# Moving the copy of the transposed du from VectorE to ScalarE in a decoder layer on eight cores

### Which function is being tuned?

```python
def step(state, inp):
    u_t, d_t, B_t, C_t = inp
    dA = jnp.exp(d_t[:, :, None] * A[None])
    dB = d_t[:, :, None] * B_t[:, None, :]
    state = dA * state + dB * u_t[:, :, None]
    y_t = jnp.einsum('bn,bdn->bd', C_t, state)
    return (state, y_t)
x0 = jnp.zeros((x.shape[0], D_INNER, D_STATE), u.dtype)
...
_, ys = jax.lax.scan(step, x0, seq_inputs)
```

### What was edited?

The copy of the transposed du from PSUM to the SBUF tile du_t is taken out of VectorE's program, where it stood between the term of step 0 and scan(0). ScalarE makes it instead, after the four exponentials of step 0 and before those of step 1. The semaphores are the same.

```diff
@@ -505,6 +505,8 @@
             act.wait_ge(derived, NEG_A)
             act.wait_ge(delta, 1)
             decays(0)
+            act.wait_ge(dut_ps, 1)
+            nc.scalar.activation(du_t[:, :], p_dut[:, 0:DI], ACT.Copy).then_inc(du_t_ready, 1)
             decays(1)
             act.wait_ge(c0_ps, 1)
             nc.scalar.activation(Cs[:, 0], p_c0[:, 0:K * T], ACT.Copy).then_inc(cs_ready, 1)
@@ -1064,8 +1066,6 @@
                                     du[:, :, :].unsqueeze(2).to_broadcast([P, NH, K, T]),
                                     p_b0[:, 0:K * T].rearrange("p (k t) -> p k t", k=K).unsqueeze(1).to_broadcast(
                                         [P, NH, K, T]), ALU.mult).then_inc(dbu0_ready, 1)
-            dve.wait_ge(dut_ps, 1)
-            nc.vector.tensor_copy(du_t[:, :], p_dut[:, 0:DI]).then_inc(du_t_ready, 1)
 
             def scan(p):
                 dve.wait_ge(decay, p + 1)
```

### What did one profiled run look like?

One profiled execution on the slowest core, in us unless ns is written; L12 is line 12 of the kernel. 1 busy time (PEld: TensorE's weight loads), 2 busy tenths in 40 slices (PEclk: granted clock), 3 DMA queues, 4 the chain that ended last, 5 costly groups with the idle time before them and its releaser, 6 DMA issues.

```text
span 63.9 us, 1316 instructions; the slowest of 8 cores (62.9 to 63.9 us)
## 1 busy us (share of the span) xinstructions
PE 59.1 (93%) x443; PEld 48.1 (75%) x443; DVE 40.0 (63%) x124; ACT 31.6 (49%) x98; POOL 28.5 (45%) x57
## 2 busy tenths in 40 slices
PE   3999999999999999979999999999999999999900
PEld 1378978776898898754868895774699999999900
DVE  4726894999999999687344634263366456654650
ACT  2574479699989960323426641522064443344200
POOL 4693999998959996840000020020006992000000
PEclk9999999999999999999999999999999999999999
DMA  0959998999999933950000000000000000000001
GB/s 0 170 56 221 271 334 168 327 326 225 291 286 304 275 98 53 123 167 0 0 10 0 0 0 0 0 0 0 0 0 10 0 0 0 0 0 0 0 0 41
DMA packets 3674, 6.00 MB, mean 94 GB/s; under 512 B 466, under 2 KB 1236, under 8 KB 3668
## 3 DMA queue, kind: packets, MB, share of 16 engines
q1 hardware_dynamic: 3524, 5.88, 36.2%
q10 hardware_dynamic: 144, 0.05, 0.3%
HBM read 5.86 MB, written 0.07 MB: 93 GB/s over the span
## 4 chain that ended last, share of the span: by engine, by line
PE 89%; DVE 4%; issue 2%; DVEq 0%; POOL 0%; POOLq 0%
PE bank L945 12%; PE bank L598 11%; PE bank L706 10%; PE bank L937 10%; PE bank L713 5%; PE bank L665 4%; PE bank L838 3%; PE bank L858 2%; DVE acc L1179 2%; PE bank L619 2%; PE bank L846 1%; PE bank L634 1%; PE bank L589 1%; PE bank L696 1%; PE bank L769 1%
## 5 line engine op out<-in xcount | busy, mean ns | idle before, releaser
L945 PE MATMUL bank<-x4t,w 128*128 128x128 f32 x64 | 12.2, 278 | 0.0
L937 PE MATMUL bank<-w,hid 128*128 128x128 f32 x64 | 11.9, 276 | 0.0
L576 ACT ACTIVATE hid<-bank,cv 128x128 f32<-128x128 f32 x16 | 5.9, 368 | 10.0 <-PE bank L945 10.0
L945 PEld LDWEIGHTS bank<-x4t,w 128*128 128x128 f32 x64 | 9.6, 192 | 0.4 <-DVE x4t L1166 0.4
L598 PE MATMUL bank<-idle 128*128 128x512 bf16 (+2 forms) x27 | 8.8, 421 | 1.0 <-POOL idle L330 1.0
L1188 DVE TENSOR_SCALAR hid<-bank,cv 128x128 f32<-128x128 f32 x16 | 5.6, 351 | 6.4 <-PE bank L945 6.4
L1076 DVE TENSOR_TENSOR_SCAN hs<-dA,bank 128x512 f32<-128x512 f32 x8 | 9.4, 1211 | 0.1
L937 PEld LDWEIGHTS bank<-w,hid 128*128 128x128 f32 x64 | 9.5, 192 | 0.0
L493 ACT ACTIVATE dA<-bank,negA 128x126 f32<-128x126 f32 x32 | 8.8, 401 | 0.2
L706 PE MATMUL bank<-diag_bn,du_t 128*128 128x256 f32 x28 | 7.3, 389 | 0.0
L706 PEld LDWEIGHTS bank<-diag_bn,du_t 128*128 128x128 f32 x28 | 5.0, 190 | 0.6
(11 more groups left out here) (248 smaller groups left out, 116.3 us busy)
## 6 DMA issues: line engine op xcount, KB each, us to landing
w<-in_W_dram SPq DMA_DIRECT2D x1, 2048.0 KB, 12.9
b2b<-in_b_dram SPq DMA_DIRECT2D x1, 512.0 KB, 6.7
ws<-in_w_self_dram SPq DMA_DIRECT2D x1, 260.0 KB
wm<-in_w_mamba_dram SPq DMA_DIRECT2D x2, 128.0 KB, 4.0
wc<-in_w_cross_dram SPq DMA_DIRECT2D x1, 256.0 KB, 3.9
wm<-in_w_mamba_dram SPq DMA_DIRECT2D x1, 161.0 KB, 4.8
X<-in_x_dram SPq DMA_DIRECT2D x1, 64.0 KB, 2.0
CT<-in_ctx_t_dram SPq DMA_DIRECT2D x1, 64.0 KB, 5.2
```

The source lines that it names most:

```text
L576: nc.scalar.activation(hid[:, f % 8, :], p_hid[f % 4][:, 0:T], ACT.Relu, bias=col("b1", f)).then_inc(hid_even, 1)
L937: nc.tensor.matmul(p_exp[e % 3][:, 0:D], hid[:, f % 8, :], w2[:, f, :], start=(f % FT == 0), stop=(f % FT == FT - 1)).then_inc(exp_ps, 1)
L945: nc.tensor.matmul(p_hid[f % 4][:, 0:T], w1[:, f // FT, (f % FT) * P:(f % FT + 1) * P], x4t[:, :], start=True, stop=True).then_inc(hid_ps, 1)
```

### How long did it take before?

| | before |
|---|---|
| median of 3 runs | 65.67 us (65.63 to 66.0) |
| profiled execution, its own time | 65.61 us |
| span of the slowest core in it | 63.9 us |
| TensorE matmul busy | 59.1 us (93%) |
| VectorE busy | 40.0 us (63%) |
| ScalarE busy | 31.6 us (49%) |
| GpSimd busy | 28.5 us (45%) |
| one scan, mean of 8 | 1.211 us |

### Did it help?

Run time went up by 0.77%.

| | before | after |
|---|---|---|
| median on the same chips, 9 runs each | 65.68 us (65.36 to 66.02) | 66.02 us (65.97 to 66.47) |
| ratio after to before | | 1.0077 (95% interval 1.004 to 1.0114) |
| spans of the eight cores in the profiled execution | 62.9 to 63.9 us | 63.8 to 64.8 us |
| chain of waits, shares of the span | PE 89%, DVE 4% | PE 55%, DVE 21% |

A forecast was written before the change was run, and what follows sets the result against it. The prediction took TensorE to bound the kernel where the change acts; du_t 0.20 us late delays its unbroken chain, so 65.67 + 0.2 = 65.87 us, range 65.65 to 66.2, with chance 0.88 of staying within 1%.

The forecast's parts named there:

- ScalarE's longer queue: On ScalarE behind the moved copy: decays(1), the copy of C and the third split follow 0.43 us later.
- scan(0) gains nothing: VectorE's first scan: loses 0.42 us of copying ahead, but needs decays(0), ending near 13.65 us; it started at 13.66.
- scan(1) waits for inject(1): VectorE's second scan: already waited some 0.2 us for TensorE's inject(1); both move 0.15 to 0.25 us later.
- du_t comes 0.20 us later: ScalarE's copy starts near 13.50 us, costs 0.43 us, so du_t is ready near 13.93 us instead of 13.73.
- ScalarE's third split of B and C, though late, would just meet TensorE: Split ends near 15.65 us instead of 15.22, about when TensorE, itself 0.2 us late, asks for it near 15.7.
- the sum, which held one term: Whole kernel: 65.67 + 0.2 = 65.87 us, slower by a third of a per cent, counted as no change.
- TensorE bounds the stretch: Where the change acts, the chain of waits stays on TensorE from 13.21 to 27.18 us, the scan's sums' end.
- The way named to a clear slowdown: ScalarE's 0.43 us not absorbed, decays(3) behind scan(2), TensorE and scans lose it all: 66.4 us; over 1% slower, chance 0.09.

### Why was the prediction right in direction and range, and too small in size?

The forecast was 65.87 us, 0.20 slower, within 1%; measured were 66.02 us beside 65.68 and a ratio of 1.0077. The main cause has two halves of nearly the same size. The stretch from VectorE's write of the clipped delta to its write of the residual x1, which holds all that the change moves, grew by 0.56 us (17.48 to 18.04, medians of the eight cores). With one tiny VectorE instruction added far ahead of the scan, which restores the places of VectorE's later instructions, 0.27 us of that stay (17.75 beside 17.48): that is ScalarE's longer queue, which the forecast named. The other 0.29 us are a pause of VectorE that the change uncovered, which the forecast did not have. The time fell inside the range all the same; as far as the pause goes, that is luck.

The division is good to about 0.05 us: among cores whose first exponential starts equally late, 0.59 to 0.60 us after delta, the stretch is 17.47, 17.79 and 18.05 us, which makes the two halves 0.32 and 0.26. It rests on the stretch alone, since the whole times with the change (1.0040 to 1.0114 of the kernel before) and with the added instruction as well (0.9989 to 1.0068) overlap.

- **That scan(0) gains nothing, since it also needs the decays of step 0, was right.** It starts 1.76 us after delta in both kernels, 0.03 us behind the end of those decays; VectorE idles 0.25 to 0.44 us ahead of it in place of copying.
- **That scan(1) waits for inject(1), TensorE's term of step 1, and so for du_t, was right.** It starts 0.11 us after inject(1) ends in both, and 2.97 and 3.29 us after delta.
- **That du_t comes 0.20 us later was too small.** The copy on ScalarE starts 1.01 us after the first decay (ScalarE's first exponential of step 0) and takes 0.40 us, as forecast. But the time of VectorE's copy was read on the slowest core alone, where it ended 1.24 us after the first decay; on the other seven it ended after 1.02 to 1.10 us. Inject(1) therefore started 1.46 us after the first decay instead of 1.16 on those seven: 0.30 us late, not 0.15 to 0.25.
- **That ScalarE's third split of B and C, though late, would just meet TensorE was right, and hid a second cause.** The split, on which TensorE's spread of C over the partitions waits, ends 3.59 us after delta, and the spread starts at 3.71. It came 0.27 us later than before and not 0.43 as forecast, because ScalarE starts the next exponential 0.26 us after the copy's start. With du_t left on time and a copy that nothing reads put on ScalarE, the late split alone made inject(2) 0.29 us late (3.80 us after delta, 3.51 before) and the stretch 0.28 us longer. With the split put early and du_t late, inject(2) was 0.32 us late (3.83). Each of the two is enough for this delay of TensorE, they cover each other, and together they cost no more than one. TensorE hands the delay on whole: in the three kernels in which y, the sum of the scan's parts, waits for it (the one before, the one with the unread copy, and the changed one with the instruction added), y starts 11.72 us after inject(2). The run with the early split did not give time back; the decays of step 1 came late in it as well.
- **The step that failed is the sum, which held one term where there were two.** VectorE pauses some 0.4 us between the 59th and the 60th instruction, waits counted, that the trace records of its program. In the kernel before, the 59th was scan(1), and the pause passed while that scan ran. With the copy gone, the 59th is the wait for scan(1)'s states, and the pause stands between that wait and the first weighing of odd states: 1.77 us from the start of scan(1) to that of the weighing instead of 1.36. Taking one memset out of the start of the kernel before, with the copy left on VectorE, brought the pause about (1.78 us, stretch 17.71, ratio 1.0045, 1.0011 to 1.0078); putting one more into the start of the changed kernel hid it again (1.35 us); putting it behind the scans did nothing (1.76 us); one more in the kernel before moved it ahead of scan(1) (0.53 us from inject(1)'s end instead of 0.11, stretch 17.71, though the whole time did not show it: 0.9997, 0.9959 to 1.0034).
- **That TensorE bounds the stretch stopped being true.** Before, the chain stayed on TensorE up to the scan's end. After, VectorE's scans are late by 0.64 us at scan(7) (12.92 us after delta, 12.28 before), TensorE by 0.32 at inject(2). The chain now ends the stretch on VectorE: scans, weighing, y_last (the sum of the last states on VectorE), y; and TensorE's weights for its last two sums wait 0.36 us for GpSimd's weighing of step 6, which needs scan(6), so that its last six sums take 1.69 us instead of 1.46. Before, y had waited 0.47 to 0.54 us for TensorE, so VectorE had slack, and the pause costs 0.29 us of its 0.41.
- **The way named to a clear slowdown, decays(3) late behind scan(2), did not occur:** in the changed kernel scan(3) starts 0.43 us after those decays have ended, since the scans are late themselves. With the pause hidden again scan(3) did wait for them (it starts 0.03 us after their end), as it had before on seven of the eight cores, the slowest being the exception; but y then still waited some 0.5 us for TensorE, so that this cost nothing.

The turn from TensorE to VectorE in rows of core 4, the kernel before in the first fence and the one after in the second:

```profile
27.04 0.49 DVE L1102 TENSOR_TENSOR y<-y_last,bank 128x128 f32<-128x128 f32 x2 [0.51 <-PE bank L713]
```

```profile
26.66 0.30 PEld L715 LDWEIGHTS bank<-hs,ident 128*128 128x128 f32 x2 [0.36 <-POOL hs L417]
27.50 0.49 DVE L1102 TENSOR_TENSOR y<-y_last,bank 128x128 f32<-128x128 f32 x2
```

What the pause is, no run shows; that it belongs to a place in VectorE's program, and not to the instruction that stands there, the four runs with an instruction added or taken away do. The Trainium skill, Runtime: NRT & Kernel Launch, section "Instruction fetch mechanics", says that an engine's instructions are fetched in blocks and that crossing a block's end is "mostly hidden". A place fixed by count agrees with that, but in the changed kernel the 0.41 us were not hidden. The traces give one more sign. They record packets of instructions, and the first one of 8192 bytes after a core's start begins 4.6 to 5.0 us after the 59th instruction (medians of eight cores) in every one of the eight kernels, so it moves with the place: 19.2 us into the span where the 59th is the wait ahead of scan(1), 19.4 where it is scan(1) in the kernel before, 20.8 and 21.6 where it is the wait behind scan(1). The trace does not say which engine such a packet is for, and none lies in the pause, so that a fetch makes the pause stays open.

### What carries over to other kernels?

Where an engine's results are wanted at once by others, count what its new work delays: all that stands behind it in that engine's order, here du_t and the third split, either of which alone held TensorE up by 0.3 us. Read the instant that a sum hangs on from all cores, not only from the slowest, where it may be the exception. And when "issue" time of 0.4 us appears behind a wait that is over, add one harmless instruction far ahead of it: if the time goes away, the change has moved the engine's program and not its work.

### What was unexpected in the hardware?

GpSimd has a pause of like length: in all eight kernels, whose GpSimd programs are the same, its first weighing of step 6 (L417 in the kernel before) starts 0.44 to 0.47 us after the record of its wait, where the weighing of step 4 starts after 0.11. Whether this too belongs to the place or to the instruction is not shown, as no run changed GpSimd's program.

The sum y_last, whose two inputs lie in SBUF, took 0.42 us on all cores in which GpSimd's kx started after it (by 0.03 to 0.11 us), and 0.77 to 0.84 us wherever kx started before it (by 0.06 to 0.13 us), in eight kernels on eight cores without an exception. In the first fence is the kernel before, in the second the one after, both on core 4 (kx is made in two instructions, merged here):

```profile
26.10 0.43 DVE L1096 TENSOR_TENSOR y_last<-hs 128x256 f32<-128x256 f32 x1
26.18 1.39 POOL L424 TENSOR_TENSOR kx<-kt,head 128x256 f32<-128x256 f32 x2 [0.15 <-ACT kt L531]
```

```profile
26.57 1.36 POOL L424 TENSOR_TENSOR kx<-kt,head 128x256 f32<-128x256 f32 x2
26.66 0.80 DVE L1096 TENSOR_TENSOR y_last<-hs 128x256 f32<-128x256 f32 x1
```

The Trainium skill, SBUF — State Buffer, section "Who interferes with whom", says that a VectorE instruction with two SBUF inputs and a GpSimd instruction that reads SBUF contend, and that the order in which they are issued decides which of them blocks. The trace agrees: VectorE's sum took 0.42 us when it was first and 0.77 to 0.84 when second, and GpSimd's first kx 0.61 us when it was first and 0.79 to 0.86 when second. It cost little here: y started 0.13 us after TensorE's last sum ended in the changed kernel, and 0.11 before.
